# A perceiver layer: entry into the second product in halves, a one-pass residual, and the second weight tile ahead of a norm

**Trace summary.** One profiled execution on the slowest core, in us unless ns is written; L12 is line 12 of the kernel. 1 busy time (PEld: TensorE's weight loads), 2 busy tenths in 40 slices (PEclk: granted clock), 3 DMA queues, 4 the chain that ended last, 5 costly groups with the idle time before them and its releaser, 6 DMA issues.

```text
span 710.6 us, 11540 instructions
## 1 busy us (share of the span) xinstructions
PE 683.3 (96%) x4722; PEld 499.5 (70%) x4722; DVE 556.0 (78%) x643; ACT 296.8 (42%) x410; POOL 114.8 (16%) x177
## 2 busy tenths in 40 slices
PE   1799899999999999999999999999999999999998
PEld 1344446888898888888888888888885444445544
DVE  5997899899899887677767777776789898594347
ACT  4999988876543333232332333232355132100000
POOL 0000000004013211321231132122101111121200
PEclk9999999999999999999999999999999999999999
DMA  8999999998959999999999999998873989999971
GB/s 362 419 419 423 420 422 392 422 421 265 207 105 195 212 211 211 186 163 177 181 166 168 193 168 160 173 197 144 147 147 56 182 163 182 217 179 234 176 151 60
DMA packets 49963, 161.23 MB, mean 227 GB/s; under 512 B 4216, under 2 KB 4472, under 8 KB 41464
## 3 DMA queue, kind: packets, MB, share of 16 engines
q0 software_dynamic: 38528, 88.09, 68.5%
q1 hardware_dynamic: 11376, 72.41, 24.8%
q10 hardware_dynamic: 8, 0.00, 0.0%
HBM read 246.47 MB, written 2.10 MB: 350 GB/s over the span
## 4 chain that ended last, share of the span: by engine, by line
PE 84%; DMA 6%; DVE 5%; ACT 4%; issue 1%; SPq 0%; DVEq 0%; ACTq 0%
PE bank L591 48%; PE bank L679 22%; PE bank L534 11%; ACT q L783 3%; DMA raw<-in_mask_t 2%; DMA raw<-in_ctx 2%; PE bank L537 1%; PE bank L695 1%; PE bank L463 1%; DVE conv L1125 1%; DVE stats L1037 1%; DMA X<-in_x 1%; DVE raw L1247 1%; DVE stats L1275 0%; ACT raw L830 0%
## 5 line engine op out<-in xcount | busy, mean ns | idle before, releaser
L591 PE MATMUL bank<-xc,ring 128*128 128x256 f16 x2016 | 222.4, 273 | 0.0
L591 PEld LDWEIGHTS bank<-xc,ring 128*128 128x128 f16 x2016 | 197.2, 98 | 23.1 <-issue 0.3
L591 PE MATMUL bank<-xc,ring_odd 128*128 128x256 f16 x1024 | 113.9, 273 | 0.0
L591 PEld LDWEIGHTS bank<-xc,ring_odd 128*128 128x128 f16 x1024 | 100.2, 98 | 11.6
L783 ACT ACTIVATE q<-raw,small 128x2048 uint8<-128x2048 f32 x32 | 65.6, 2088 | 2.8 <-DMA raw<-in_ctx 2.6
L470 PE MATMUL bank<-conv,xt 128*128 128x512 f16 x256 | 58.0, 379 | 8.8 <-DVE conv L1125 7.0
L427 POOL DMA_DIRECT2D ring<-in_down x56 | 30.5, 546 | 162.7 <-PE bank L679 135.3
L389 POOL DMA_DIRECT2D ring<-in_gate x28 | 20.4, 728 | 217.9 <-ACT raw L830 114.4
L470 PEld LDWEIGHTS bank<-conv,xt 128*128 128x128 f16 (+1 forms) x256 | 24.6, 98 | 42.0 <-issue 11.0
L1125 DVE TENSOR_SCALAR conv<-q,small 128x2048 f16<-128x2048 uint8 x32 | 40.4, 1282 | 7.7 <-ACT q L783 7.0
L679 PE MATMUL bank<-ring,hid_c 128*128 128x512 f16 x208 | 46.2, 379 | 0.0
(11 more groups left out here) (172 smaller groups left out, 965.8 us busy)
## 6 DMA issues: line engine op xcount, KB each, us to landing
raw<-in_ctx SPq DMA_DIRECT2D x32, 1024.0 KB, 17.4
ring<-in_down POOLq DMA_DIRECT2D x56, 512.0 KB, 7.6
raw<-in_mask_t SPq DMA_DIRECT2D x16, 1024.0 KB, 14.0
raw<-in_w_t SPq DMA_DIRECT2D x15, 1024.0 KB, 11.7
ring<-in_gate POOLq DMA_DIRECT2D x28, 512.0 KB, 11.4
ring<-in_up POOLq DMA_DIRECT2D x28, 512.0 KB, 14.2
ring_odd<-in_gate POOLq DMA_DIRECT2D x26, 512.0 KB, 10.9
ring_odd<-in_up POOLq DMA_DIRECT2D x26, 512.0 KB, 13.3
```

The costliest lines, as they stand in the source:

```text
L591: last = nc.tensor.matmul(to[:, g * 2 * P:(g + 1) * 2 * P], w_block(n, x, p)[:, g, k, :], xc[:, c, k, :, :].rearrange("p h r -> p (h r)"), ...
```

**Starting point.**

| what | before |
|---|---|
| median of 3 runs | 712.59 us |
| the profiled execution's own time | 712.45 us |
| its span in the trace | 710.6 us |
| TensorE busy | 683.3 us (96% of the span) |
| VectorE busy | 556.0 us (78%) |
| ScalarE busy | 296.8 us (42%) |
| share of TensorE in the chain that ended last | 84% |
| granted TensorE clock | 0.9 or more of full speed in all 40 slices |

**Reference program.**

```python
x = x + matmul(fake_quant(layernorm(x)), fake_quant(ctx))        # ctx: 2 x 2048 x 2048
block_on = mask.reshape(64, 32, 64, 32).astype(float32).sum(axis=(1, 3)) > 0
w_masked = weight * repeat_32x32(block_on)                       # 2048 x 2048
x = x + einsum('bsk,nk->bsn', layernorm(x), w_masked)
x = x + ffn(layernorm(x))                                        # 7168 hidden, gate, up, down
```

**Change tried.** The last context tile is quantised and converted in two halves, with semaphores of their own, and TensorE starts its last tile on the first half. The first mask is summed in two halves, and flags and products of the first two banks follow the first half. Batch 0's row residual `X` is split on VectorE in two parts of type fp32r (`x_hi`, `x_lo`, in the place of the two `w_lo` buffers), under the last context tiles, and the fp32 identity matmuls (two passes each) become two fp32r matmuls of one pass. TensorE's tile 1 of batch 0 goes ahead of batch 1's transposes, and tile 0 of batch 1 waits for its copies bank by bank. On VectorE, the flags of tile 1 and the product of its first half go ahead of batch 1's variance, the second half ahead of its normalisation. A few small VectorE pieces move: the scale constants earlier, the last piece of `x_low` for batch 0 to tile 5.

```diff
+        x_hi, x_lo = (w_lo[:, n, :] for n in range(2))
...
                     for k in range(KT - LATE, KT):
-                        if j == 0:
+                        if b == 1 and j == 0:
+                            pe.wait_ge(conv_half, 1)
+                        elif j == (NB // 2 if b == 1 else 0):
                             pe.wait_ge(conv_ready, c + k + 1)
...
-            pe.wait_ge(x1_copied[0], NB)
+            pe.wait_ge(residual_split, 2)
             for j in range(NB):
-                nc.tensor.matmul(bank[j][:, :], ident[:, :], X[:, 0, j * BANK:(j + 1) * BANK],
-                                 start=False, stop=False)
+                for part in (x_hi, x_lo):
+                    nc.tensor.matmul(bank[j][:, :], ident_r[:, :], part[:, j * BANK:(j + 1) * BANK],
+                                     start=False, stop=False)
+            stage2_row_tile(1, 0)
             transposes(1, 4, 1)
-            stage2_row_tile(1, 0)
-            pe.wait_ge(fp32_ready, 8)
-            stage2_row_tile(0, 1).then_inc(weight_used, 1)
+            for j in range(NB):
+                pe.wait_ge(fp32_ready, 4 + j + 1)
+                last = stage2_bank(0, 1, j)
+            last.then_inc(weight_used, 1)
             stage2_row_tile(1, 1).then_inc(weight_used, 1)
...
+            def last_context():
+
+                act.wait_ge(raw_in[RAW - 1], CTX_TILES // RAW * 16)
+                act.wait_ge(conv_ready, CTX_TILES - CONV)
+                for h in range(2):
+                    half = slice(h * D // 2, (h + 1) * D // 2)
+                    nc.scalar.activation(ctx8[CONV - 1][:, half], raw[:, RAW - 1, half], ACT.Identity, bias=z2,
+                                         scale=r2).then_inc(ctx_half if h == 0 else ctx_quantised, 1)
...
+            def first_mask_sum():
+
+                act.wait_ge(raw_in[0], 16 * (1 + CTX_TILES // RAW))
+                for c in range(2):
+                    cols = slice(c * D // 2, (c + 1) * D // 2)
+                    nc.scalar.activation(raw[:, 0, cols], raw[:, 0, cols].bitcast(I32), ACT.Copy,
+                                         accum_out=blk_tot[:, c:c + 1]).then_inc(mask_half if c == 0 else mask_read, 1)
+
             fp32_copies(8, 0)
-            context(*range(28, CTX_TILES))
-            mask_sum(0, 0, 0)
+            context(*range(28, CTX_TILES - 1))
+            last_context()
+            first_mask_sum()
             x1_copies(1)
             mask_sum(1, 0, 1)
             root(3, 1)
...
+            vec.tensor_scalar(ident_r[:, :], ident[:, :], 0.0, None, ALU.add)
+            vec.tensor_scalar(x_hi, X[:, 0, :], 0.0, None, ALU.add).then_inc(residual_hi, 1)
+
+            def residual_low(h):
+
+                half = slice(h * D // 2, (h + 1) * D // 2)
+                dve.wait_ge(residual_hi, 1)
+                vec.tensor_tensor(x_lo[:, half], X[:, 0, half], x_hi[:, half].bitcast(F32),
+                                  ALU.subtract).then_inc(residual_split, 1)
+
+            context(26)
+            residual_low(0)
...
             context(27)
+            residual_low(1)
...
-            blocks_on(0, 1, 0)
-            mask_weights_0(0, 1, 2, 3)
+            first_blocks_on(0)
+            mask_weights_0(0, 1)
+            first_blocks_on(1)
+            mask_weights_0(2, 3)
             for j in range(NB):
                 dve.wait_ge(x1_copied[1], j + 1)
                 last = vec.bn_stats(stats[:, 1, 6 * j:6 * j + 6], bank[4 + j][:, :])
-            then(last)
+            count[0] += 1
+            last.then_inc(step, 1)
+            blocks_on(1, 1, 4)
+            dve.wait_ge(raw_in[3], 16 * (1 + CTX_TILES // RAW))
+            mask_weights(3, 0, NBLK // 2)
+            dve.wait_ge(step, count[0])
             scaled_variance(1)
+            mask_weights(3, NBLK // 2, NBLK)
             normalise_half(3, 1, s12, copied=x1_copied[1])
-            blocks_on(1, 1, 2)
-            masked_tile(1)
-            blocks_on(2, 1, 4)
+            blocks_on(2, 1, 6)
             masked_tile(2)
             x_low(1, SPLIT.start, SPLIT.stop)
             low_tile(2, 2)
...
             for k in range(5, 9):
                 next_mask(k)
+                if k == 5:
+                    x_low(0, 14, 16)
                 last_low(k)
```

More of the change, by code:

```diff
@@ L98, in perceiver_layer @@
         ident = sb("ident", [P, P], F32)
+        ident_r = sb("ident_r", [P, P], F32R)
         gs = sb("gs", [P, FT], F32)
@@ L185, in perceiver_layer @@
         ctx_quantised = sem("ctx_quantised")
+        ctx_half = sem("ctx_half")
+        conv_half = sem("conv_half")
+        mask_half = sem("mask_half")
         conv_ready = sem("conv_ready")
@@ L194, in perceiver_layer @@
         x_hi_ready = sem("x_hi_ready")
+        residual_hi = sem("residual_hi")
+        residual_split = sem("residual_split")
         weight_used = sem("weight_used")
@@ L1196, in _ @@
             scaled_variance(0)
[L1197 to L1203, removed]
+            context(21)
             dve.wait_ge(max_all, 1)
@@ L1211, in _ @@
             vec.tensor_scalar(us[:, :], us[:, :], fscale, 1.0 / XSCALE, ALU.mult, ALU.mult).then_inc(scale_ready, 1)
+            context(22)
+            inverse_root(2, 0, s12)
+            for j in range(NB):
+                normalised_bank(0, j, x1_copied[0])
+                if j % 2:
+                    context(23 + j // 2)
+            context(25)
+            dve.wait_ge(ident_ready, 2)
+            vec.tensor_scalar(ident_r[:, :], ident[:, :], 0.0, None, ALU.add)
[7 more added lines that the diff above has]
+            residual_low(0)
             def x_low(b, lo, hi):
@@ L1222, in _ @@
                               ALU.add).then_inc(x_hi_ready, 1)
+            x_low(0, 2, 6)
             context(28)
-            x_low(0, 2, 6)
+            x_low(0, 6, 10)
             context(29)
-            x_low(0, 6, 10)
             context(30)
+            dve.wait_ge(conv_used, CTX_TILES - CONV)
+            for h in range(2):
+                half = slice(h * D // 2, (h + 1) * D // 2)
+                dve.wait_ge(*((ctx_half, 1) if h == 0 else (ctx_quantised, CTX_TILES)))
+                vec.tensor_scalar(conv[:, CONV - 1, half], ctx8[CONV - 1][:, half], zc2, None,
+                                  ALU.subtract).then_inc(conv_half if h == 0 else conv_ready, 1)
             x_low(0, 10, 14)
-            context(31)
-            x_low(0, 14, 16)
             def blocks_on(k, n, value):
@@ L1269, in low_tile, with first_blocks_on @@
                                       w_hi[:, m % 2, half].bitcast(F32), ALU.subtract).then_inc(w_lo_ready, 1)
-            blocks_on(0, 1, 0)
-            mask_weights_0(0, 1, 2, 3)
+            def first_blocks_on(c):
+                dve.wait_ge(*((mask_half, 1) if c == 0 else (mask_read, 1)))
+                vec.tensor_scalar(blk_on_t[:, c:c + 1, :], blk_tot[:, c:c + 1].unsqueeze(2).to_broadcast([P, 1, BLK]),
+                                  0.0, None, ALU.is_gt).then_inc(mask_step, 1)
+                dve.wait_ge(mask_step, 2 * c + 1)
+                vec.transpose(blk_on[:, c * BLK:(c + 1) * BLK], blk_on_t[:, c, :]).then_inc(mask_step, 1)
+                dve.wait_ge(mask_step, 2 * c + 2)
+            first_blocks_on(0)
+            mask_weights_0(0, 1)
+            first_blocks_on(1)
+            mask_weights_0(2, 3)
             for j in range(NB):
@@ L1285, in _ @@
             for k in range(3, 5):
-                blocks_on(k, 1, 2 * k)
+                blocks_on(k, 1, 2 * k + 2)
                 masked_tile(k)
@@ L1299, in next_mask @@
                 if k % 2:
-                    blocks_on(k, 2, 10 + k - 5)
+                    blocks_on(k, 2, 12 + k - 5)
                 masked_tile(k, (k + 1) % 2)
@@ L1310, in _ @@
             last_low(KT - 2)
-            blocks_on(KT - 1, 1, 20)
+            blocks_on(KT - 1, 1, 22)
             masked_tile(KT - 1)
```

**Estimate beforehand.** TensorE was taken to bound the kernel from 104.91 us. A slide of 2.4 to 3.0 us less 0.1 to 0.2 slack gave 2.2 to 2.8 us stall, 714.8 to 715.4; forecast 715.0 us, range 712.6 to 716.0.

**Effect.** The edit hardly moved the run time (+0.38%).

The kernel became slower: 715.03 us median of 9 runs (714.71 to 716.54), against 712.71 us of 9 runs of the kernel before beside them (712.03 to 713.35). The ratio is 1.0038, with a 95% interval of 1.0029 to 1.0047. That is 2.3 us more. The profiled execution took 715.66 us and is 0.63 us above the median; its span is 713.9 us.

The account below looks back on a forecast made before the run.

Parts of the forecast that it names:

- The gain on paper: TensorE's entry: one-pass identity matmuls give back about 1.6 us, the halved entry perhaps 0.3 us, together 1.9 us.
- The prediction's own two terms, 3.60 and 1.82: Batch 0's residual on TensorE: eight fp32 identity matmuls take 3.60 us, eight one-pass matmuls would take 1.82 us.
- The entry in halves: Last context tile and first mask: the first weights queue behind the mask, so the first product starts perhaps 0.3 us sooner.
- The waits that eat the gain: TensorE at the entry: waits for the second tile's weights and batch 1's copies, about a microsecond each.
- The slide, 2.4 to 3.0 us: ScalarE's third mask sum, at 103.15 us before, and all ScalarE does behind it start 2.4 to 3.0 us later.
- The slack, 0.1 to 0.2 us: Low part starting at 151.90 us: first half ends near 153.1 us, TensorE needs it at 153.2, slack 0.1 to 0.2.
- That the two engines can't catch up: ScalarE and VectorE up to the low part at 151.90 us: no slack absorbs the slide; 2.2 to 2.8 us stall.
- the rival account: TensorE's entry waits are the loss; with the third mask's sum moved, 711.7 to 712.6 us; no chance given.
- The other side: ScalarE and VectorE catch up before that low part, only removed passes and entry count: 710.7 us; chance of faster 0.14.

**Why the prediction was right.**

It gave 715.0 us; the measured time is 715.03 us, 0.38% slower than before. The main cause: the new order on VectorE delays batch 1's norm, ScalarE sums the third mask only behind that norm, and the chain of ScalarE and VectorE that prepares the split weights has almost no slack against TensorE. With the new order alone in the old kernel the time was 714.83 us, 2.1 us of the 2.3; with the order put back in the changed kernel it was 713.04 us, no different from before within its interval (ratio 0.9994 to 1.0014). "The slide" is how much later a piece starts than in the kernel before, both counted from ScalarE's sum of the second mask; "the slack" is how far ahead of TensorE's need that chain delivered weight tile 9 before.

- **The gain on paper, 1.9 us.** The identity matmuls in one pass were to give 1.6 us; from the first product to their end TensorE needed 5.54 us in place of 7.10, so 1.56. (The prediction's own two terms, 3.60 and 1.82, differ by 1.78; its 1.6 fits only from the start of the identity matmuls to that of the next matmul before, 102.86 - 99.42 = 3.44, less 1.82.) The entry in halves was to give about 0.3 us, since the first weights come in behind the mask. VectorE waited 0.94 us for those weights, and its first product started 0.26 us later in absolute time, 0.16 us earlier when the later mask of that execution is allowed for. The step was right; this part is worth nearly nothing.
- **The waits that eat the gain, about a microsecond each.** They were 0.67 us for the second tile's weights and 1.07 us for batch 1's copies. The first ended when VectorE had delivered the first of that tile's two halves, which it works off on either side of the variance. Right, with the first a little smaller. Neither these waits nor the gain enters the forecast of 715.0 us, which is the old time plus the slide less the slack.
- **The slide, 2.4 to 3.0 us.** ScalarE's third mask sum started at 106.27 us in place of 103.15, a slide of 2.70 us; at tile 9's low part it was still 2.68 us. With the new order alone the slide at the third mask's sum was 2.42 us, and with the order put back in the changed kernel 0.29.
- **The slack, 0.1 to 0.2 us.** This term was a little small. The trace of the kernel before has TensorE's first matmul of tile 9 here (timeline of TensorE, start and length first):

```profile
153.44 0.39 PE L534 MATMUL bank<-w_hi,xt_hi 128*128 128x512 f32 x1
```

  VectorE's first half of that low part started at 151.90 us and reached TensorE 1.27 us after its start (155.00 to 156.27 in the trace after), so at 153.17. The slack was 0.27 us. The prediction had counted 166 matmuls up to tile 9 from the start of a long merged stretch (the kernel has 168 ahead of it), and this put TensorE's need at 153.2 us, 0.2 us early. Slide less slack, 2.68 - 0.27, is 2.41 us; the medians differ by 2.32.
- **That the two engines can't catch up.** A copy of 1.70 us done twice on ScalarE, behind an untouched entry, cost 1.65 us at the end. So a delay in this chain went to the end nearly whole. And with the third mask's sum moved into a gap on ScalarE, the two weight tiles used in fp32 ended 1.1 us earlier than before, yet the kernel took 713.63 us, 0.9 us more than before: the later norm, with the transposes behind it, still left a slide of 0.96 us at tile 9. That rules out the rival account, in which TensorE's waits at the entry are the loss.
- **The other side, 710.7 us, if the engines caught up.** No run came near it. The kernel with the order put back was expected to be held at the old time by the slack at tile 9, and it took 713.04 us. In its profile the reason was another: TensorE, having finished the residual earlier, waited 1.56 us for batch 1's norm, and its transposes started 5.51 us after the second mask's sum, as before (5.53). So the removed passes paid nothing there, because the norm and not the residual was what these transposes waited for. TensorE then also ran below its full clock, but that was not what kept the gain away: eight of the ten executions had a mean granted clock of 0.999 or 1.000, and their median is 712.87 us, still not below the 712.75 of the kernel before. Whether the norm alone holds these eight, or the slack at tile 9 too, was not seen.

That the forecast came within 0.03 us is luck: its own terms span 714.8 to 715.4 us, and single executions of the changed kernel 714.71 to 716.54. The mechanism and the size of each term are what the runs bear out.

**What to carry to other kernels.**

Before work is saved on the busiest engine, look at the engines that feed it and measure, tile by tile, how far ahead they deliver: an engine with 42% busy time can be without slack, as ScalarE was here, since it and VectorE wait for each other in turns. Moving a product ahead of a norm moved everything that hangs on the norm, on all engines; follow the move to the place where the feeding chain and the fed engine come closest, here 50 us behind the change. And a wait that a shorter piece of work uncovers must be named first: here behind the residual stood the norm, and behind the halved mask a DMA.

**What the runs showed of the hardware.**

In one execution with the order put back, TensorE waited 1.56 us, at full clock before the wait. The granted clock then averaged 0.65 of full speed over the next 3.5 us and 0.77 over the 2.1 us behind them, so TensorE ran partly at its lower level of 1.2 GHz; 16 transposes took 3.36 us in place of 2.00. A wait on TensorE can thus cost more than its own length. The length of the wait alone doesn't decide it: in the same trace a wait of 1.77 us that ended at 25.33 us and one of 1.50 us that ended at 74.86 us were followed by stretches with a granted clock of 1.00, and of ten executions of that kernel only two had a mean granted clock as low as 0.997. In the changed kernel TensorE waited 0.84, 0.67 and 1.07 us at the entry, with a granted clock of 1.00 in every stretch that was looked at.

An fp32 matmul of 512 columns stands in the trace as two records 0.43 us apart, 0.86 us in all, against 0.227 us for one record of fp32r: 3.8 times. These two records are the "two passes" that the change and the prediction speak of. The Trainium skill, in "FP8 and Floating Point Precision", section "TensorE Precision Notes", says that true FP32 takes four passes through the array; the times agree with that, and the number of records would make one think of two.
